# Sixteen columns instead of thirty-two through the small products of a GRU and a coupled oscillator network

## The chip, the cores and the metric

The kernel runs on the 8 cores of one Trainium2 chip. Each core computes 8 of the 64 sequences, with all weights of its own and no exchange between cores. The metric is the device time of the slowest core in microseconds (us).

## What is computed

A GRU runs over 64 time steps; its states are added to the input. That sum drives a FitzHugh-Nagumo network, which is integrated with one fourth-order Runge-Kutta step for each time step; its trace is added to the sum.

```python
def cell(h, x):                                   # GRU, D = 512
    gi = x @ W_ih + b_ih
    gh = h @ W_hh + b_hh
    i_r, i_z, i_n = jnp.split(gi, 3, axis=-1)
    h_r, h_z, h_n = jnp.split(gh, 3, axis=-1)
    r = jax.nn.sigmoid(i_r + h_r)
    z = jax.nn.sigmoid(i_z + h_z)
    n = jnp.tanh(i_n + r * h_n)
    return (1.0 - z) * n + z * h

def _derivative(q, p, drive, coupling, bias):     # four of these in a step
    i_couple = jnp.tanh(q) @ coupling.T           # 512 x 512
    dq = q - q ** 3 / 3.0 - p + drive + i_couple + bias
    dp = EPSILON * (q + ALPHA - BETA * p)
    return (dq, dp)

x = x + _L0_cond_ref(cond_2048, x, ...)           # GRU over T = 64
x = x + _L1_cond_ref(cond_2048, cond_2048, x, ...)  # RK4 over T = 64
```

## The kernel before

Features lie on the partitions: 512 features are KC = 4 tiles of 128, and the B = 8 sequences of a core are columns. Every float32 matrix is held as two float16 matrices, a high and a low part, and so is every moving vector. A product of two such pairs is the sum of low weights times the high part of the vector, high weights times its high part, and high weights times its low part.

**One product.** The moving tensors `hmov` (GRU state) and `mov` (tanh of the oscillator state) have a slot of SLOT columns for each tile of features (lines 83 to 88). With STREAM = 4 * B = 32, a slot is 56 columns: 24 of zeros, 8 of the high part (`HI`), 8 of the low part (`LO`), 16 of zeros. Low weights stream the columns 0 to 32 of it, so that the high part is the last 8; high weights stream the columns 24 to 56, so that both parts are at the front. The result goes into a slot of the same width in PSUM, whose columns at `HI` collect the two products with the high part and whose columns at `LO` collect the third; VectorE adds both, each with one instruction (`columns`, line 633). All other columns of the slot hold zeros that nobody reads.

**The coupling stages** (`stage`, line 282): 4 in a time step, each with 16 products with low weights, then 16 with high weights, by halves of the features, so that VectorE and ScalarE can start on a half: `add_low` and `next_q` read the sums, `tanh` makes the high half of the next stage's vector (line 446), `low_tanh` the low half (line 707). Each stage needs the one before.

**The recurrent sums** (`gru_sums`, line 258, products on lines 263 and 265): 32 products each for candidate, reset and update gate of the next time step. TensorE runs in the order in which the program lists its work, and the order is written out by hand (`two_steps`, line 364): fourth stage of a step, candidate sums, first stage, reset sums, second stage, update sums, third stage, and then the fourth stage of this step without anything between. The loop over two steps runs 2 times, then 12 times with `late_input_row` (line 251), then for the remaining steps without. `late_input_row` computes one row of the input gates of the second half of the sequence, with 256 columns a product (line 231): 9 products ahead of one fourth stage, 3 ahead of the next one.

**Ahead of the loop** the weights arrive by DMA, ScalarE and VectorE split them, and TensorE computes the input gates of the first half with 256, 64 and 192 columns a product.

Of the kernel before, what the change touches and what calls it, by code (L numbers as in the profile page):

```python
# [49 lines left out]
def gru_fhn(nc, x, cond, w_ih, w_hh, vecs_in, coupling, out):  # L50
    _, NX, KC, CX = x.shape
    B = cond.shape[2]
# [27 lines left out]

    STREAM = 4 * B
    AT_HI = STREAM - B
    AT_LO = STREAM
    SLOT = AT_HI + STREAM
    HI, LO = slice(AT_HI, AT_HI + B), slice(AT_LO, AT_LO + B)
    WITH_LOW_WEIGHTS, WITH_HIGH_WEIGHTS = slice(0, STREAM), slice(AT_HI, SLOT)

# [827 lines left out]
```

## Time and profile before

| | |
|---|---|
| median of 3 runs | 462.65 us (461.83 to 463.31) |
| profiled execution | 462.28 us, its span 460.4 us (slowest core; the others from 457.9) |
| TensorE, matmul | busy 409.7 us, 14,672 instructions |
| TensorE, weight load | busy 397.2 us, 14,672 instructions |
| VectorE | busy 430.3 us, 3,429 instructions |
| ScalarE | busy 294.7 us |
| GpSimd | busy 221.5 us |

How to read it: a matmul's printed duration holds its way through the array, of which much lies beside the next matmuls, so the pace of products is read from one start to the next. The granted clock of TensorE is given as a share of 2.4 GHz. The chain of work that ended last goes back from the last instruction, at each step to what released it. In the timeline, a count at the end of a row (x16) means consecutive instructions of one kind merged into a row, from the first start to the last end; what stands in brackets is the engine's idle time before it and who ended it. PE is TensorE's matmul, DVE VectorE, ACT ScalarE, POOL GpSimd.

### The profile page before, as it was taken

The page shows a single profiled execution, that of the slowest core. Times are in us where ns is not written, and L with a number is a line of the kernel's source. Part 1 is how long each engine was busy: PE and PEld are TensorE (multiplying, and loading weights), DVE is VectorE, ACT ScalarE, POOL GpSimd, SP SyncE. Part 2 cuts the span into 40 slices and gives each one's busy share as a digit, 9 for nine tenths or more (in the row PEclk, how much of TensorE's full clock was granted, in tenths as well). Part 3 has the DMA queues.
Part 4 walks back from the last instruction along what each step waited for, and adds up shares of the span by engine and source line. Part 5 has one row for each costly group of instructions (what it writes and reads, how often), then busy time and mean ns, then how long its engine had stood idle before and what let it go on. Part 6 is the DMA issues. An engine that isn't in the chain of part 4 may idle for free.

```text
span 460.4 us, 37349 instructions; the slowest of 8 cores (457.9 to 460.4 us)
## 1 busy us (share of the span) xinstructions
PE 409.7 (89%) x14672; PEld 397.2 (86%) x14672; DVE 430.3 (93%) x3429; ACT 294.7 (64%) x2043; POOL 221.5 (48%) x914
## 2 busy tenths in 40 slices
PE   0797898999999999999999889988898889988894
PEld 0697888999999999999998888988898888988894
DVE  2868999999999999999999999999999999999996
ACT  3786656666666666666666666666666666666663
POOL 0004665554455445544554555554554555555552
PEclk9998799999999999999999999999999999999996
DMA  6980000000000000000000000000000000000000
GB/s 150 327 258 4 6 6 0 6 14 1 2 1 13 1 1 1 1 14 1 1 1 17 2 1 1 1 14 1 1 1 12 1 1 1 1 14 1 1 1 14
DMA packets 5839, 10.27 MB, mean 22 GB/s; under 512 B 896, under 2 KB 1920, under 8 KB 5760
## 3 DMA queue, kind: packets, MB, share of 16 engines
q1 hardware_dynamic: 5760, 9.47, 6.9%
q14 instruction: 60, 0.49, 0.3%
q8 instruction: 19, 0.31, 0.3%
HBM read 8.42 MB, written 1.05 MB: 21 GB/s over the span
## 4 chain that ended last, share of the span: by engine, by line
PE 79%; DVE 7%; ACT 4%; SPq 3%; issue 3%; DMA 3%; POOL 0%; POOLq 0%; DVEq 0%
PE cur L289 45%; PE rn_b L265 11%; PE rn_b L263 11%; PE z_b L265 6%; PE z_b L263 5%; SPq L215 3%; ACT mov L446 3%; PE x_b L231 3%; DMA whh_raw<-in_w_hh 3%; DVE part L627 2%; DVE q L627 2%; DVE lin L627 1%; DVE mov L707 1%; ACT gi L406 0%; DVE w L627 0%
## 5 line engine op out<-in xcount | busy, mean ns | idle before, releaser
L289 PE MATMUL cur<-mov,cpl_lo 128*128 128x32 f16 x4096 | 143.1, 177 | 31.9 <-ACT mov L446 30.5
L289 PEld LDWEIGHTS cur<-mov,cpl_lo 128*128 128x128 f16 x4096 | 122.4, 96 | 39.9 <-ACT mov L446 37.9
L289 PE MATMUL cur<-mov,cpl_hi 128*128 128x32 f16 x4096 | 146.5, 177 | 1.2 <-DVE mov L707 1.2
L289 PEld LDWEIGHTS cur<-mov,cpl_hi 128*128 128x128 f16 x4096 | 125.2, 96 | 2.0 <-DVE mov L707 1.7
L263 PE MATMUL rn_b<-hmov,whh_lo 128*128 128x32 f16 x2048 | 118.5, 177 | 0.0
L265 PE MATMUL rn_b<-hmov,whh_hi 128*128 128x32 f16 x2048 | 118.5, 176 | 0.0
L446 ACT ACTIVATE mov<-q 128x16 f16<-128x16 f32 x384 | 79.6, 207 | 52.2 <-DVE q L627 52.2
L263 PEld LDWEIGHTS rn_b<-hmov,whh_lo 128*128 128x128 f16 x2048 | 108.4, 96 | 0.0
L265 PEld LDWEIGHTS rn_b<-hmov,whh_hi 128*128 128x128 f16 x2048 | 108.2, 95 | 0.0
L707 DVE TENSOR_TENSOR mov<-t,mov 128x16 f16<-128x16 f32 x512 | 91.2, 178 | 5.7
L627 DVE SCALAR_TENSOR_TENSOR part<-cur,base 128x16 f32<-128x16 f32 x512 | 86.4, 174 | 4.0 <-PE cur L289 1.0
L531 POOL TENSOR_TENSOR zs<-zs,zterm 128x32 f32<-128x32 f32 x192 | 48.3, 252 | 65.1 <-ACT zterm L395 65.0
L447 ACT ACTIVATE t<-q 128x16 f32<-128x16 f32 x384 | 76.6, 199 | 0.0
L263 PE MATMUL z_b<-hmov,whh_lo 128*128 128x32 f16 x1024 | 59.6, 177 | 0.6 <-issue 0.6
L446 ACT ACTIVATE mov<-qraw 128x16 f16<-128x16 f32 x128 | 26.6, 208 | 51.7 <-DVE qraw L627 51.7
L265 PE MATMUL z_b<-hmov,whh_hi 128*128 128x32 f16 x1024 | 59.6, 177 | 0.0
L627 DVE SCALAR_TENSOR_TENSOR q<-cur,part 128x16 f32<-128x16 f32 x384 | 58.8, 169 | 0.0
L263 PEld LDWEIGHTS z_b<-hmov,whh_lo 128*128 128x128 f16 x1024 | 54.4, 96 | 0.7 <-issue 0.7
L265 PEld LDWEIGHTS z_b<-hmov,whh_hi 128*128 128x128 f16 x1024 | 54.3, 96 | 0.0
L531 POOL TENSOR_TENSOR lin<-lin,lin_term 128x32 f32<-128x32 f32 x192 | 47.9, 250 | 9.7 <-DVE hn L627 0.4
L627 DVE SCALAR_TENSOR_TENSOR v<-sq,q 128x32 f32<-128x32 f32 x256 | 51.3, 200 | 0.0
L721 DVE TENSOR_TENSOR sq<-q 128x32 f32<-128x32 f32 x256 | 50.8, 198 | 0.0
(80 smaller groups left out, 808.2 us busy)
## 6 DMA issues: line engine op xcount, KB each, us to landing
wih_raw<-in_w_ih SPq DMA_DIRECT2D x12, 256.0 KB, 8.5
whh_raw<-in_w_hh SPq DMA_DIRECT2D x12, 256.0 KB, 9.7
xr<-in_x SPq DMA_DIRECT2D x2, 512.0 KB, 9.8
cpl_raw<-in_coupling SPq DMA_DIRECT2D x4, 256.0 KB, 11.8
out<-y SPq DMA_DIRECT2D x8, 128.0 KB, 2.1
vecs<-in_vecs SPq DMA_DIRECT2D x1, 14.0 KB, 2.1
h<-in_cond SPq DMA_DIRECT2D x1, 16.0 KB, 6.9
```

What stands on the lines that cost most here:

```text
L215: sp.dma_start(to[:, k, gate_features(gate)], source[k * P:(k + 1) * P, gate_features(gate)]).then_inc(arrived[gate][k], 16)
L231: last = nc.tensor.matmul(out_cols, wp, xp, start=start and k == e == 0, stop=False, skip_group_check=True)
L263: nc.tensor.matmul(slot[:, WITH_LOW_WEIGHTS], whh[1][:, k, m * P:(m + 1) * P], hmov[:, k, WITH_LOW_WEIGHTS], start=first and i == k == 0, ...
L265: last = nc.tensor.matmul(slot[:, WITH_HIGH_WEIGHTS], whh[0][:, k, m * P:(m + 1) * P], hmov[:, k, WITH_HIGH_WEIGHTS], start=False, stop=Fa ...
L289: return nc.tensor.matmul(slot[:, cols], wp[:, k, m * P:(m + 1) * P], t[:, k, cols], start=start, stop=False, skip_group_check=True)
L446: nc.scalar.activation(mov[n % 2][:, k0:k1, HI], src[:, k0:k1, :], ACT.Tanh).then_inc(th_done, 1)
L447: nc.scalar.activation(t32[:, k0:k1, :], src[:, k0:k1, :], ACT.Tanh).then_inc(t32_done, 1)
L531: return nc.gpsimd.tensor_tensor(flat(o), flat(a), flat(b), op)
L627: return nc.vector.scalar_tensor_tensor(out=o, in0=a, scalar=k, in1=b, op0=op0, op1=op1)
L707: nc.vector.tensor_tensor(mov[n % 2][:, k0:k1, LO], t32[:, k0:k1, :], mov[n % 2][:, k0:k1, HI], ALU.subtract).then_inc(tl_done, 1)
L721: nc.vector.tensor_tensor(flat(sq), flat(q[s]), flat(q[s]), ALU.mult).then_inc(sq_done, 1)
```

## The change

One constant: `STREAM` is 2 * B = 16 instead of 4 * B = 32. What follows from it are AT_HI = 8 (was 24), AT_LO = 16 (was 32) and SLOT = 24 (was 56). A slot is then 8 columns of zeros, 8 of the high part and 8 of the low part. Low weights stream the columns 0 to 16, high weights the columns 8 to 24. The slots in PSUM are 24 columns wide. The number of instructions on every engine, their order and their waits stay as they are.

```diff
-    STREAM = 4 * B
+    STREAM = 2 * B
     AT_HI = STREAM - B
     AT_LO = STREAM
     SLOT = AT_HI + STREAM
     HI, LO = slice(AT_HI, AT_HI + B), slice(AT_LO, AT_LO + B)
     WITH_LOW_WEIGHTS, WITH_HIGH_WEIGHTS = slice(0, STREAM), slice(AT_HI, SLOT)
```

## Rows read from the trace of the kernel before

**Rows 1.** The page: busy us, share of the span and instructions of each engine.

```profile
PE 409.7 (89%) x14672; PEld 397.2 (86%) x14672; DVE 430.3 (93%) x3429; ACT 294.7 (64%) x2043; POOL 221.5 (48%) x914
```

**Rows 2.** The page: shares of the chain that ended last, by line.

```profile
PE cur L289 45%; PE rn_b L265 11%; PE rn_b L263 11%; PE z_b L265 6%; PE z_b L263 5%; SPq L215 3%; ACT mov L446 3%; PE x_b L231 3%; DMA whh_raw<-in_w_hh 3%; DVE part L627 2%; DVE q L627 2%; DVE lin L627 1%; DVE mov L707 1%; ACT gi L406 0%; DVE w L627 0%
```

**Rows 3.** Groups by form, TensorE: busy us, mean ns | idle before.

```profile
L289 PE MATMUL cur<-mov,cpl_hi 128*128 128x32 f16 x4096 | 146.5, 177 | 1.2 <-DVE mov L707 1.2
L289 PE MATMUL cur<-mov,cpl_lo 128*128 128x32 f16 x4096 | 143.1, 177 | 31.9 <-ACT mov L446 30.5 <-DVE cpl_lo L627 1.3
L263 PE MATMUL rn_b<-hmov,whh_lo 128*128 128x32 f16 x2048 | 118.5, 177 | 0.0
L265 PE MATMUL rn_b<-hmov,whh_hi 128*128 128x32 f16 x2048 | 118.5, 176 | 0.0
```

**Rows 4.** Timeline (start us, us long): first and last of 32 candidate products.

```profile
269.30 0.18 PE L263 MATMUL rn_b<-hmov,whh_lo 128*128 128x32 f16 x1
...
270.07 0.18 PE L265 MATMUL rn_b<-hmov,whh_hi 128*128 128x32 f16 x1
```

**Rows 5.** Chain in order of time (start us, us): two successive fourth stages.

```profile
268.42 1.03 PE cur L289 x32
...
274.89 1.03 PE cur L289 x32
```

**Rows 6.** Timeline: a third stage, and what follows until the fourth.

```profile
273.24 0.20 ACT L446 ACTIVATE mov<-q 128x16 f16<-128x16 f32 x1
...
273.33 0.55 PE L289 MATMUL cur<-mov,cpl_lo 128*128 128x32 f16 x16
...
273.74 0.55 PE L289 MATMUL cur<-mov,cpl_hi 128*128 128x32 f16 x16
...
274.34 0.17 DVE L627 SCALAR_TENSOR_TENSOR part<-cur,base 128x16 f32<-128x16 f32 x1
...
274.89 0.21 PE L289 MATMUL cur<-mov,cpl_lo 128*128 128x32 f16 x2 [0.60 <-ACT mov L446]
```

**Rows 7.** Timeline: nine late input products, first one and the stage behind.

```profile
129.90 0.27 PE L231 MATMUL x_b<-xhi,wih_hi 128*128 128x256 f16 x1
...
130.88 0.55 PE L289 MATMUL cur<-mov,cpl_lo 128*128 128x32 f16 x16
```

**Rows 8.** Timeline: first and last of 48 products of 64 columns.

```profile
28.31 0.19 PE L231 MATMUL cur<-xhi,wih_hi 128*128 128x64 f16 x1
...
29.68 0.19 PE L231 MATMUL cur<-xhi,wih_lo 128*128 128x64 f16 x1
```

**Rows 9.** Stretches: length, busy us (products) PE, PEld, DVE, ACT, POOL, granted clock, DMA.

```profile
46.00:49.20 3.20, 3.20 (x123) 3.20 (x123) 3.11 (x27) 1.88 (x14) 1.95 (x10) 0.50 0.02 5
...
240.00:300.00 60.00, 54.95 (x2097) 53.85 (x2093) 58.84 (x493) 38.75 (x287) 31.47 (x133) 1.00 0.02 4
...
450.00:453.00 3.00, 1.81 (x60) 1.60 (x56) 2.87 (x23) 1.62 (x14) 1.59 (x7) 0.86 0.00 0
453.00:456.00 3.00, 2.07 (x64) 1.86 (x64) 2.35 (x20) 1.28 (x11) 0.96 (x4) 0.50 0.02 5
```

**Rows 10.** Timeline at a granted clock of 0.50: 32 reset products.

```profile
46.24 0.19 PE L263 MATMUL rn_b<-hmov,whh_lo 128*128 128x32 f16 x1
...
47.07 0.19 PE L265 MATMUL rn_b<-hmov,whh_hi 128*128 128x32 f16 x1
```

**Rows 11.** Timeline of the kernel's first products: two, nine apart.

```profile
14.32 0.42 PE L231 MATMUL x_b<-xhi,wih_lo 128*128 128x256 f16 x1
...
16.24 0.42 PE L231 MATMUL x_b<-xhi,wih_lo 128*128 128x256 f16 x1
```

**Rows 12.** Timeline at 0.50: last 16 products of a stage, their reader.

```profile
41.86 0.59 PE L289 MATMUL cur<-mov,cpl_hi 128*128 128x32 f16 x16
...
42.48 0.17 DVE L627 SCALAR_TENSOR_TENSOR part<-cur,base 128x16 f32<-128x16 f32 x1
```

## The prediction

> **What bounds the kernel now.** I read the engine shares first: VectorE is busy for 93% of the span and TensorE for 89% [rows 1]. A share does not say which of the two sets the end, so the chain that ended last comes next. It gives the coupling products alone 45% and the reset and candidate sums 22% [rows 2]. TensorE therefore sets most of the pace.
>
> The groups by form show what it does there. There are 4,096 low and 4,096 high coupling products, and 2,048 products on each of the two lines of the reset and candidate sums [rows 3]. Lines 263 and 265 add 1,024 each for the update gate, so there are 14,336 products of 32 columns. That is 224 in each of the 64 steps. Their printed duration of 177 ns is mostly pipeline and is not their price. The price is the time from one start to the next: the 32 products of one candidate sum start between 269.30 and 270.07 us, 31 gaps in 0.77 us, or **25 ns each** [rows 4].
>
> One step takes 274.89 - 268.42 = 6.47 us [rows 5]. Its 224 products need 224 x 25 ns = 5.60 us. The rest is almost all in one place. Three of the four coupling stages of a step have recurrent sums ahead of them, which cover the way from the finished sums through VectorE and ScalarE back to TensorE. There TensorE is later than its data, though only just: the second half's tanh ends at 273.44, and its first product starts 8 x 25 ns after 273.33, at 273.53, so 0.09 us later [rows 6]. Ahead of the fourth stage nothing is queued. The last 16 products of the stage before start from 273.74, the last of them at 274.11. The sum's reader on VectorE starts at 274.34 and the next stage at 274.89: TensorE issues nothing new for 0.75 us (the 0.60 in the row's brackets counts from the printed end of the last product) [rows 6].
>
> **What the change does, part by part.**
>
> *Columns.* Every product streams 16 columns in place of 32; the number of products, of weight loads and of waits stays as it is. Is a column on the path? At the full clock the answer can be read from wider products. Nine 256-column products start between 129.90 and 130.88 us, 109 ns each [rows 7]; 64-column ones start between 28.31 and 29.68 us, 47 gaps, 29 ns each [rows 8]. That is 80 ns for 192 columns, or 0.416 ns a column. On this line 32 columns would take 16 ns, and they take 25. So 32 columns are already under a floor that does not come from columns, and 16 stay on it. **At the full clock the term is 0**, with 25 ns as the upper end. If there were no floor it would be 9 ns; the row at 32 columns speaks against that.
>
> *The end of a stage.* The last product of a stage streams 16 columns less, 6.7 ns at 0.416 ns a column. Only the uncovered link feels it: 64 x 6.7 ns = 0.4 us at most, and less where VectorE's queue is what the reader waits for. At the half clock (below) 16 columns take as long as 32 do now, and the gain is 0.
>
> *The clock.* TensorE's clock has two levels here, 2.4 GHz (granted 1.00) and 1.2 GHz (0.50). In the steady steps 1.00 is granted, with 2,097 products in 60 us. In the last steps, when no recurrent sums are left, TensorE starts 60 products in the 3 us from 450 on; from 453 to 456 the clock is at 0.50, though the products keep coming [rows 9]. Near 46 us, after the waits of the start, it was at 0.50 for some microseconds too. The changed kernel still starts about 105 products in 3 us, but with 16 columns each: 1,680 columns, where the 60 products ahead of the fall at the end had 1,920. So through the whole loop it streams less than this kernel did just before it lost the clock. I take it that **the clock falls to 1.2 GHz soon after the loop begins, and stays there for most of it**.
>
> The Trainium skill, TensorE: Matmul & The Clock Gate, section "What's actually happening", says that "the default state is throttled, and activity releases the throttle"; read as how steadily instructions keep the engine occupied, that speaks for a clock that holds, as in the second rival. The end of this trace, with products in every stage and 0.50 granted, speaks against that reading.
>
> *What the lower clock costs.* (a) The products. At 0.50, the 32 products of a reset sum start between 46.24 and 47.07 us, 26.8 ns each [rows 10]. For 256 columns the first products of the kernel show the lower pace, 9 gaps from 14.32 to 16.24 us, 213 ns each [rows 11] (the record of the clock starts only later; the pace, half of 109 ns, tells the level). 213 ns / 256 = 0.833 ns a column, which is 26.7 ns for 32: at this level 32 columns are the bound. 16 columns would be 13.3 ns, again under the floor. The trace does not show the floor at the lower level. It is at most 26.7 ns, the pace of 32 columns, and nothing shows less than 25. I take 25, since the rows at both levels together fit the larger of a fixed 25 ns and the columns' time. Then (a) is 0. At the other end it is 224 x 1.67 ns = 0.37 us a step, all on the path as TensorE is late in three links of four, and for 62 steps **23 us**.
>
> The same page, section "Weight-path perf modes", puts a fast load of a full weight at 128/4 = 32 cycles in theory; as an estimate from that, 32 cycles at 1.2 GHz are 26.7 ns. By that rule a weight load and not the columns would set the pace, the upper end would hold, and the sum would be the one of the first rival.
>
> (b) The link at the end of a stage. At 0.50 the reader starts 42.48 - 41.86 = 0.62 us after the first of the last 16 products [rows 12]; at 1.00 it is 0.60 [rows 6], and 15 gaps of 1.67 ns are 0.025 of it. The link does not depend on the clock but for the columns: 0.
>
> (c) **The late input rows.** Twelve times, in steps of the first half, a row of the second half's input gates is computed: nine 256-column products in one uncovered link and three in the next one. The nine start over 0.98 us now [rows 7] and replace the 0.75 us of idle time, so they reach past it by 0.23. At 213 ns they take 1.92 us, so 0.94 us more, all on the path. The three go from 0.33 to 0.64 us and still fit under 0.75. That is 12 x 0.94 = **11.3 us**. Should TensorE get its full clock back for some of them, because they stream many columns themselves, it is less; 6 us for half of them is the lower bound that I keep.
>
> *Smaller zeros and slots.* The three fills with zeros shrink and the slots in PSUM lie closer. The fills stand at the start, under the weights' transfers; the readers fetch the same number of elements. Both 0.
>
> *Sum.* The profiled execution took 462.28 us (span 460.4 and 1.9 around it), beside a median of 462.65. Columns 0, stage ends 0, products at the lower clock 0 (to +23), late rows +11.3 (from +6): 462.3 + 11.3 = **473.6 us**.
>
> **Rivals.**
>
> 1. *The clock falls and the products slow down.* The pace of 16 columns at 1.2 GHz is 26.7 ns, as that of 32: 473.6 + 23.1 = 496.7 us. For it: no row shows a faster start at this clock. Against it: 26.7 is just what 32 columns cost, so columns explain that row without a second cause.
>
> 2. *The clock holds.* The engine receives as many instructions as before, and only the stage ends are left: 462.3 - 0.4 = 461.9 us, no change that can be measured. For it: the loop never lost the clock for long with 2,097 products in 60 us. Against it: the fall at the end, with more columns.
>
> 3. *Faster.* The 25 ns are not a floor; half the columns bring down the pace at the full clock. Place: the three covered links and their sums. VectorE's answers are 0.09 us ahead of TensorE there, so no more than 3 x 0.09 = 0.27 us a step can come out before the data are late instead: 62 x 0.27 = 17 us, 445 us. It decides from the point where the clock holds and the pace falls below about 23 ns. Against it: 32 columns stand 9 ns above the line of the wider products.
>
> 4. *The change doesn't do what it says*: a product could still stream zeros on both sides. The slices follow from STREAM, so low-weight products take the columns from 0 to 16 and high-weight ones from 8 to 24. I give this no weight of its own.
>
> **How the numbers follow.** Forecast 0.50, first rival 0.34, second 0.08, third 0.04; 0.04 is left for something slower that I do not see. The time predicted is that of the forecast, 473.6 us. The range reaches from 467 (half of the late rows at the full clock, and a little gained elsewhere) to 498 (first rival, and a microsecond for its steps' start); it leaves out the second and third rival, 0.12, and part of the rest. A measurement of this kernel can tell about 0.3% from no change. Faster by more: third rival, 0.04. Within 0.3%: second rival, 0.08. Slower: 0.88.
>
> **What would show it.** The granted clock of the steady steps: near 0.50 from some 40 us on. The start-to-start time of a recurrent sum's products: 25 ns is the forecast, 26.7 the first rival, under 23 with a full clock the third. A step without late rows: 6.47 us in the forecast, 6.84 in the first rival. The nine late products: 1.92 us in place of 0.98. The forecast is wrong from its base if 1.00 is granted through the loop; it is wrong in size if the stages' links grow, so that the 0.75 us of idle time becomes longer at the lower clock.

## The result, and the profile after

The changed kernel takes **489.92 us** (median of 4 runs, 489.0 to 490.5), the kernel before 462.37 beside it: a ratio of 1.059, 95% interval 1.057 to 1.062. It is 27.5 us slower. The time lies in the range, 467 to 498, only because the range reached up to the first rival: the forecast of 473.6 had 11.3 us of the loss.

The page of the kernel after: span, busy time by engine, granted clock in 40 slices, and the chain that ended last by engine and line.

```profile
span 488.2 us, 37349 instructions; the slowest of 8 cores (485.3 to 488.2 us)
...
PE 443.2 (91%) x14672; PEld 423.1 (87%) x14672; DVE 438.5 (90%) x3429; ACT 293.9 (60%) x2043; POOL 224.8 (46%) x914
...
PEclk9985555556655655556655555555555555555555
...
PE 83%; DVE 6%; SPq 3%; ACT 3%; DMA 2%; issue 2%; POOL 0%; POOLq 0%; DVEq 0%
PE cur L289 44%; PE rn_b L263 11%; PE rn_b L265 11%; PE x_b L231 6%; PE z_b L263 5%; PE z_b L265 5%; SPq L215 3%; DMA whh_raw<-in_w_hh 2%; ACT mov L446 2%; DVE part L627 2%; DVE q L627 1%; DVE mov L707 1%; DVE lin L627 1%; ACT gi L406 0%; DVE w L627 0%
```

TensorE is the busier of the two engines now, VectorE fell from 93% to 90% [rows 1]. The late input rows (x_b, line 231) have 6% of the chain, where they had 3% [rows 2]. The clock is at 5 or 6 tenths for nearly the whole loop.

Stretches of the kernel after, columns as in [rows 9].

```profile
25.00:30.00 5.00, 5.00 (x123) 4.64 (x122) 4.40 (x7) 3.58 (x7) 0.00 (x0) 0.81 1.01 330
44.00:80.00 36.00, 32.28 (x1130) 31.20 (x1127) 34.92 (x268) 21.96 (x160) 22.61 (x82) 0.50 0.02 4
110.30:113.50 3.20, 3.20 (x134) 3.20 (x132) 3.09 (x27) 2.34 (x19) 1.99 (x9) 1.00 0.01 3
114.00:120.00 6.00, 6.00 (x204) 5.49 (x202) 5.80 (x49) 3.95 (x28) 2.87 (x12) 0.50 0.00 0
300.00:360.00 60.00, 54.64 (x1988) 53.82 (x1986) 57.67 (x470) 36.84 (x276) 30.03 (x124) 0.50 0.01 3
```

From 300 to 360 us TensorE is busy for 91% of the time with 1,988 products, and 0.50 is granted; the kernel before had 1.00 with 2,097 products [rows 9]. In the first half the clock comes back for a few microseconds at a time, behind late input rows, as from 110 to 113 us.

Timeline of the kernel after (start us, us long): pairs of 256-column products early on, of reset products at 1.00, of late rows at 0.50, then the end of a step at 0.50.

```profile
24.52 0.30 PE L231 MATMUL cur<-xhi,wih_lo 128*128 128x256 f16 x1
...
25.70 0.31 PE L231 MATMUL cur<-xhi,wih_lo 128*128 128x256 f16 x1
...
111.51 0.17 PE L263 MATMUL rn_b<-hmov,whh_lo 128*128 128x16 f16 x1
...
111.91 0.17 PE L263 MATMUL rn_b<-hmov,whh_lo 128*128 128x16 f16 x1
...
135.86 0.37 PE L231 MATMUL x_b<-xhi,wih_hi 128*128 128x256 f16 x1
...
137.73 0.62 PE L289 MATMUL cur<-mov,cpl_lo 128*128 128x16 f16 x16
...
300.46 0.57 PE L289 MATMUL cur<-mov,cpl_hi 128*128 128x16 f16 x16
...
301.07 0.17 DVE L627 SCALAR_TENSOR_TENSOR part<-cur,base 128x16 f32<-128x16 f32 x1
...
301.63 0.60 PE L289 MATMUL cur<-mov,cpl_lo 128*128 128x16 f16 x16 [0.60 <-ACT mov L446]
...
302.53 0.17 PE L263 MATMUL rn_b<-hmov,whh_lo 128*128 128x16 f16 x1
...
303.36 0.17 PE L265 MATMUL rn_b<-hmov,whh_hi 128*128 128x16 f16 x1
```

At 0.50, the 32 products of a candidate sum start from 302.53 to 303.36: 31 gaps, **26.8 ns** each, where it was 25 [rows 4]. At 1.00 the same 16 columns start 16 gaps apart in 111.91 - 111.51 = 0.40 us, 25 ns. The late rows take 1.87 us from their first product to the stage behind them, where they took 0.98 [rows 7].

Chain of the kernel after in order of time (start us, us): the nine late products of the first and of the twelfth pair of steps, then two successive fourth stages, and a first stage.

```profile
92.37 1.93 PE x_b L231 x9
...
252.51 1.93 PE x_b L231 x9
...
281.33 1.05 PE cur L289 x32
...
288.10 1.05 PE cur L289 x32
...
303.53 0.85 PE cur L289 x32
```

The same view of the kernel before, for the late products and a first stage, which did not stand among its rows.

```profile
90.47 0.99 PE x_b L231 x9
...
235.31 0.99 PE x_b L231 x9
...
270.25 0.83 PE cur L289 x32
```

A step without late rows takes 288.10 - 281.33 = 6.77 us, before 6.47 [rows 5]: +0.30. A pair of steps with late rows takes (252.51 - 92.37) / 11 = 14.56 us, before (235.31 - 90.47) / 11 = 13.17: +1.39. Twelve such pairs give 16.7 us and the other 38 of 62 steps 11.4, together 28.1 us of the 27.5 measured.

### The profile page after: what moved, and what is told of

Read it like the earlier page. It is cut to its first block, busy times and chain, and to the rows that moved or that the text cites. A ratio compares the mean times of both kernels' runs of the same rounds, so it can differ in the third digit from the quotient of the medians.

```text
span 488.2 us, 37349 instructions; the slowest of 8 cores (485.3 to 488.2 us)
## 1 busy us (share of the span) xinstructions
PE 443.2 (91%) x14672; PEld 423.1 (87%) x14672; DVE 438.5 (90%) x3429; ACT 293.9 (60%) x2043; POOL 224.8 (46%) x914
## 4 chain that ended last, share of the span: by engine, by line
PE 83%; DVE 6%; SPq 3%; ACT 3%; DMA 2%; issue 2%; POOL 0%; POOLq 0%; DVEq 0%
PE cur L289 44%; PE rn_b L263 11%; PE rn_b L265 11%; PE x_b L231 6%; PE z_b L263 5%; PE z_b L265 5%; SPq L215 3%; DMA whh_raw<-in_w_hh 2%; ACT mov L446 2%; DVE part L627 2%; DVE q L627 1%; DVE mov L707 1%; DVE lin L627 1%; ACT gi L406 0%; DVE w L627 0%
## 5 line engine op out<-in xcount | busy, mean ns | idle before, releaser
L289 PE MATMUL cur<-mov,cpl_lo 128*128 128x16 f16 x4096 | 148.2, 174 | 26.7 <-ACT mov L446 25.6
L289 PEld LDWEIGHTS cur<-mov,cpl_lo 128*128 128x128 f16 x4096 | 130.8, 104 | 37.5 <-ACT mov L446 34.8
L289 PE MATMUL cur<-mov,cpl_hi 128*128 128x16 f16 x4096 | 148.7, 174 | 1.0 <-DVE mov L707 1.0
L289 PEld LDWEIGHTS cur<-mov,cpl_hi 128*128 128x128 f16 x4096 | 130.4, 104 | 1.7 <-DVE mov L707 1.4
L263 PE MATMUL rn_b<-hmov,whh_lo 128*128 128x16 f16 x2048 | 123.7, 174 | 0.0
L265 PE MATMUL rn_b<-hmov,whh_hi 128*128 128x16 f16 x2048 | 123.7, 173 | 0.0
L263 PEld LDWEIGHTS rn_b<-hmov,whh_lo 128*128 128x128 f16 x2048 | 114.9, 103 | 0.0
L265 PEld LDWEIGHTS rn_b<-hmov,whh_hi 128*128 128x128 f16 x2048 | 114.9, 103 | 0.0
L263 PE MATMUL z_b<-hmov,whh_lo 128*128 128x16 f16 x1024 | 62.4, 174 | 0.2 <-DVE whh_lo L627 0.2
L265 PE MATMUL z_b<-hmov,whh_hi 128*128 128x16 f16 x1024 | 62.3, 174 | 0.0
```

The lines of the kernel that those rows point to most:

```text
L263: nc.tensor.matmul(slot[:, WITH_LOW_WEIGHTS], whh[1][:, k, m * P:(m + 1) * P], hmov[:, k, WITH_LOW_WEIGHTS], start=first and i == k == 0, ...
L265: last = nc.tensor.matmul(slot[:, WITH_HIGH_WEIGHTS], whh[0][:, k, m * P:(m + 1) * P], hmov[:, k, WITH_HIGH_WEIGHTS], start=False, stop=Fa ...
L289: return nc.tensor.matmul(slot[:, cols], wp[:, k, m * P:(m + 1) * P], t[:, k, cols], start=start, stop=False, skip_group_check=True)
```

## Experiments

The theory after the result (A): the columns act through TensorE's clock alone. At 1.2 GHz these products, with full weights of 128 columns, do not start closer than 26.7 ns however few columns they stream, and late rows take twice their time. Its rival: narrow products, or the closer slots, cost something themselves.

**Coupling products of 48 columns, recurrent sums of 16.** The recurrent sums are as in the changed kernel; the coupling products stream more.

```diff
-    STREAM = 2 * B
+    STREAM = 6 * B
...
+    G_STREAM = 2 * B
+    G_AT_HI = G_STREAM - B
+    G_SLOT = G_AT_HI + G_STREAM
...
-        hmov = sb("hmov", [P, KC, SLOT], F16)
+        hmov = sb("hmov", [P, KC, G_SLOT], F16)
```

> Coupling products stream 48 columns, recurrent sums 16 as in the changed kernel (8 of zeros, slots of 24 in PSUM). Theory A (the loss comes from TensorE's clock and from nothing else of the narrow products): the engine streams 128 x 48 + 96 x 16 = 7,680 columns a step against 7,168 before, the clock stays at 1.00 in the loop, every product starts 25 ns after the one before, and the time is that of the kernel before, 462 us, within 2 us. Theory B (narrow products or close slots cost something themselves): 96 of the 224 products of a step still have it, so 96/224 of 27.5 us, 474 us.

Measured: 464.28 us beside 462.42, ratio 1.006 (1.003 to 1.010); three of the five runs took 464.2 to 464.3 and two 467.9 to 468.0. The profile is of one of 467.92. Span and mean granted clock of three of its cores:

```profile
core 0: 463.3 us, clock 0.987
core 1: 458.9 us, clock 1.000
...
core 5: 466.1 us, clock 0.971
```

By the median 25 of the 27.5 us are gone, although 6,144 products still have 16 columns and close slots. The six cores other than 0 and 5 end between 458.5 and 460.3 us, as those of the kernel before did. What is left, 1.9 us by the median and more in this execution, lies on cores that lost the clock for a while, core 5 after the waits of the start: 0.59 was granted to it from 40 to 60 us and 0.76 from 60 to 80. There products of 48 columns are dearer: most of its coupling products between 44 and 56 us start 40 ns apart, which is 48 x 0.833. Theory B, 474 us, is out.

**No zeros at all.**

```diff
-    STREAM = 2 * B
-    AT_HI = STREAM - B
-    AT_LO = STREAM
-    SLOT = AT_HI + STREAM
+    AT_HI = 0
+    AT_LO = B
+    SLOT = 2 * B
...
-    WITH_LOW_WEIGHTS, WITH_HIGH_WEIGHTS = slice(0, STREAM), slice(AT_HI, SLOT)
+    WITH_LOW_WEIGHTS, WITH_HIGH_WEIGHTS = slice(0, B), slice(0, SLOT)
```

> No zeros at all: 8 columns with low weights, 16 with high weights, slots of 16. Theory A (lower clock, where something that does not depend on the columns sets a pace of 26.7 ns): the same 490 us as the changed kernel, within 1.5 us, granted clock near 0.5, and starts still 26.7 ns apart. Theory B (each column taken away costs): a quarter of the columns goes again, so slower by some 10 us, 500 us. Theory C (26.7 ns at the lower clock still has a part of the columns in it): 112 of 224 products a step get faster, by up to 1.7 ns each, up to 12 us less, 478 us.

Measured: 491.05 us, ratio 1.063 (1.061 to 1.064). Two successive fourth stages in its chain:

```profile
403.91 1.05 PE cur L288 x32
410.68 1.05 PE cur L288 x32
```

A step takes 6.77 us, as with 16 columns, so 8 columns in place of 16 in half of the products bring nothing and cost nothing at the lower clock. Theories B (500) and C (478) are out. The microsecond above the changed kernel goes with the clock: 0.54 on every core, without the short returns, where the changed kernel has 0.55 to 0.57.

**The late rows without their width.** They stream 16 of 256 columns, so most of the second half's input gates are left out.

```diff
-                input_row(x_b[0][:, 0:CX], 1, lambda k: wih[0][:, k, bass.ds(m * P, P)],
-                          lambda k: wih[1][:, k, bass.ds(m * P, P)], True, features=features)
+                input_row(x_b[0][:, 0:2 * B], 1, lambda k: wih[0][:, k, bass.ds(m * P, P)],
+                          lambda k: wih[1][:, k, bass.ds(m * P, P)], True, slice(0, 2 * B), features)
```

> The changed kernel, but the late input rows stream 16 of their 256 columns, so that the input gates of the second half of the sequence are not all computed. Theory A (two parts: 0.295 us for each of about 62 steps by the slower pace, and 0.81 us for each of 12 pairs of steps by the late rows at half the pace): a pair of steps with late rows takes 13.53 us as any other at this clock, against 14.56, so 12 x 1.03 = 12 us less than the changed kernel, 478 us, and the short returns of the full clock in the first half are gone. Theory B (the late rows do no harm of their own, the pace of products is everything): 490 us less only 2 or 3 us, 487 us.

Measured: 477.49 us, ratio 1.033 (1.031 to 1.035), 12.4 us less than the changed kernel. In its chain, fourth stages two steps apart in the first half, where the late rows are:

```profile
105.92 1.06 PE cur L289 x32
...
119.47 1.06 PE cur L289 x32
```

A pair takes 13.55 us now, 119.47 - 105.92. The 12.4 us are the late rows' whole price at the lower clock. At the full one they cost 12 x 0.23 = 2.8 us, by the prediction's own sum and by the chain before (13.17 - 2 x 6.47 = 0.23), so 9.6 us come from their doubling, net of the short returns of the clock. The other 18 us of the loss belong to the pace of 26.7 ns.

**The pace measured by itself.** Series of products behind the last stage of the changed kernel, into a bank that nobody reads.

```diff
+            def series(cols, features=P, n=32):
+
+                for j in range(n):
+                    nc.tensor.matmul(x_b[1][0:features, 0:cols], wih[0][:, j % KC, 0:features], xhi[:, 0, j % KC, 0:cols],
+                                     start=True, stop=True, skip_group_check=True)
+
+            KINDS = ((8, P), (16, P), (24, P), (16, 64), (16, 32), (16, 16), (32, P))
```

> The changed kernel with series of 32 products each behind its last stage, into a bank that nobody reads: first at the lower clock with 8, 16 and 24 columns and 128 weight columns, then 16 columns with 64, 32 and 16 weight columns, then 32 columns; 64 wide products; then the same kinds again between wide products, at the full clock. Theory A (the weight load sets 26.7 ns at the lower clock): 8, 16, 24 and 32 columns all start 26.7 ns apart at the lower clock and 25 ns apart at the full one, and another number of weight columns changes the pace at the lower clock while 16 columns stay. Theory B (a fixed part and the columns): 8 columns start earlier than 24, by 13 ns at most. Theory C (neither: a fixed pace of the sequencer that follows the array's clock a little): 26.7 ns whatever the columns and the weights. The time of this kernel says nothing else; it is some 15 us longer by the added work.

Measured: 518.18 us. All products of the series stand on one line, which the timeline merges into one row, so their single starts were averaged: at the lower clock 26.7 ns for 8, 16 and 24 columns, 27.3 for 32; with 16 columns and 64, 32 and 16 weight columns 54, 27.4 and 25.0. At the full clock 25.0 to 25.4 ns for all but 64 weight columns, 32.4. Theory B, with 8 columns earlier than 24, and theory C, one pace whatever the weights, are out. The next run shows this by rows.

**Each series on a line of its own**, 48 products long, and bare weight loads ahead of them.

```diff
+            for j in range(48):
+                nc.tensor.ldweights(wih[0][:, j % KC, 0:P])
+            for j in range(48):
+                nc.tensor.matmul(*product(j, 8, 128), start=True, stop=True, skip_group_check=True)
+            for j in range(48):
+                nc.tensor.matmul(*product(j, 16, 128), start=True, stop=True, skip_group_check=True)
...
```

> The same series again behind the changed kernel's last stage, 48 products each and each on a line of its own, and ahead of them 48 weight loads with no product at all. Theory A (the fast load of 128 weight columns takes 32 cycles of the array's clock, 26.7 ns at 1.2 GHz and 13.3 at 2.4): bare loads and products of 8, 16, 24 and 32 columns all 26.7 ns apart at the lower clock, 16 columns with 16 weight columns 25 ns; at the full clock 25 ns for all of these, the bare loads 25 or less. Theory B (a pace of the whole load and product pair that follows the clock): the bare loads start well under 26.7 ns apart at the lower clock. The time says nothing else.

Measured: 530.91 us. Its timeline, TensorE's products: each row is a series, from its first start to the end of its last product. 128*64 means 64 weight columns, 128x16 means 16 streamed columns. The first seven ran at a granted clock of 0.50, the last five at 1.00.

```profile
486.66 1.44 PE L396 MATMUL x_b<-xhi,wih_hi 128*128 128x8 f16 x48 [2.07 <-issue]
487.96 1.43 PE L398 MATMUL x_b<-xhi,wih_hi 128*128 128x16 f16 x48
489.24 1.43 PE L400 MATMUL x_b<-xhi,wih_hi 128*128 128x24 f16 x48
490.60 2.73 PE L402 MATMUL x_b<-xhi,wih_hi 128*64 128x16 f16 x48
493.26 1.45 PE L404 MATMUL x_b<-xhi,wih_hi 128*32 128x16 f16 x48
494.56 1.35 PE L406 MATMUL x_b<-xhi,wih_hi 128*16 128x16 f16 x48
495.84 1.46 PE L408 MATMUL x_b<-xhi,wih_hi 128*128 128x32 f16 x48
...
512.74 1.35 PE L422 MATMUL x_b<-xhi,wih_hi 128*128 128x24 f16 x48
...
515.35 1.69 PE L426 MATMUL x_b<-xhi,wih_hi 128*64 128x16 f16 x48
...
521.09 1.35 PE L434 MATMUL x_b<-xhi,wih_hi 128*16 128x16 f16 x48
...
523.69 1.35 PE L438 MATMUL x_b<-xhi,wih_hi 128*128 128x32 f16 x48
...
526.20 1.36 PE L442 MATMUL x_b<-xhi,wih_hi 128*128 128x48 f16 x48
```

Take off the last product's own duration, 0.17 to 0.19 us (0.20 with 64 weight columns), and divide by 47 gaps. At the lower clock 8, 16, 24 and 32 columns give 27.0, 26.8, 26.6 and 27.0 ns: the streamed columns do not matter. With 16 columns kept, 64 weight columns give 54 ns, 32 give 27 and 16 give 25.1: **the weight columns do**. At the full clock 24, 32 and 48 columns and 16 weight columns all give 25 ns, and 64 weight columns 32. The series of 16 columns that was meant for the full clock ran at 0.50; for 16 columns the pace at 1.00 is the one of the run before, 25.1 ns. Fewer weight columns also mean fewer output rows, and no run holds those apart; but output rows cannot explain that 64 weight columns are slower than 128.

The Trainium skill, TensorE: Matmul & The Clock Gate, section "Weight-path perf modes", lets a fast load work on full weights of 128 columns only and gives it 128/4 = 32 cycles in theory. It puts that figure beside 8-bit floats, and the weights here are 16-bit floats; taken for them all the same, as an estimate, full weights need 32 / 1.2 = 26.7 ns at the lower clock. The section "LDWEIGHTS (loading the stationary operand)" of the same page of the Trainium skill puts a load, in ns, at its weight columns / 1.2, as an estimate 53.3 ns for 64. The rows at the lower clock agree with both, 26.8 and 54; at the full clock 64 weight columns took 32 ns, and there the second figure does not hold.

The bare loads answer to neither theory of this run. On the weight load's own rows they are 48 in 2.30 us at the lower clock and 48 in 1.98 at the full one, 47 and 40 ns apart, slower than with a product behind each:

```profile
484.41 2.30 PEld L394 LDWEIGHTS <-wih_hi 128*128 128x128 f16 x48
...
504.66 1.98 PEld L412 LDWEIGHTS <-wih_hi 128*128 128x128 f16 x48
```

So the price of a load by itself stays open; what is shown is the pace of load and product together, and that it goes with the weight's width.

**Between 16 and 32 columns.** One line: `STREAM = 3 * B`.

> 24 columns in every product, half of the way. Theory A (the time follows the clock, not the columns): the engine streams 3/4 of the columns of the kernel before; where 0.50 is granted a step takes 6.77 us and where 1.00 is granted 6.47, so that the time is 462.4 + 27.5 x (1 - c) / 0.44 for a mean granted clock c on the slowest core; I expect c between 0.55 and 0.75 and 478 to 490 us. Theory B (half of the columns taken away, half of the loss): 476 us with whatever clock.

Measured: 477.58 us, ratio 1.031 (1.028 to 1.033). Stretches of its slowest core, with a mean granted clock of 0.70:

```profile
80.00:250.00 170.00, 164.85 (x5743) 158.48 (x5740) 159.79 (x1325) 107.86 (x787) 84.45 (x351) 0.85 0.01 4
250.00:455.00 205.00, 187.09 (x6836) 184.16 (x6833) 197.65 (x1614) 126.62 (x946) 103.69 (x426) 0.58 0.01 4
...
300.00:360.00 60.00, 54.62 (x1989) 53.75 (x1986) 57.75 (x472) 37.03 (x278) 29.91 (x123) 0.53 0.01 3
```

The time by itself does not decide. It lies just under the 478 to 490 us expected by theory A, and theory B's 476 us is nearer than theory A's sum for 0.70, 462.4 + 27.5 x 0.30 / 0.44 = 481 us. The trace shows why A's sum is too high: the full clock fell mainly on the first half (0.85 against 0.58), where each pair of steps is worth 1.39 us and not 0.60. An estimate made after the run takes the halves apart, with 0.56 and 0.50 granted to the changed kernel in the same two stretches: 16.7 x 0.15 / 0.44 + 11.4 x 0.42 / 0.50 = 15.3 us, 477.7 us in all. From 300 to 360 us, at 0.53 and with half as many columns again, it has as many products as the changed kernel, 1,989 and 1,988: there the columns bring nothing.

**More columns.** One line: `STREAM = 36`, with slots of 64 columns.

> 36 columns in every product (28 of zeros on one side, 64 columns a slot, which fills the bank). Theory A (25 ns is the pace of a product at the full clock as long as its columns take less; the columns matter through the clock alone): 25 ns from start to start, clock 1.00 in the loop and less often 0.50 after the waits of the start, 462 us, within 1 us of the kernel before. Theory B (each column costs some time of its own, and the narrow kernel lost it elsewhere): 4 more columns at 0.416 ns for 14,336 products, 24 us more, 486 us.

Measured: 463.45 us beside 462.83, ratio 1.0007 (0.9993 to 1.0020). A stretch of its slowest core:

```profile
300.00:360.00 60.00, 54.51 (x2078) 53.46 (x2074) 58.81 (x492) 38.70 (x287) 31.43 (x131) 1.00 0.02 6
```

No difference, so 25 ns is a floor also from the other side, and theory B (486) is out. Nothing run here beats the kernel before.

## Why the prediction was wrong in size

*The clock* was forecast right: 0.50 from some 40 us on for most of the loop, against the second rival. The experiments bear out that it was the columns: with 48 in the coupling products, or 36 in all, and the same instructions, it held. The prediction quotes "activity releases the throttle" from the Trainium skill, TensorE: Matmul & The Clock Gate, section "What's actually happening". The trace speaks against reading this as a matter of how steadily products come: with TensorE busy at 91% the clock stayed low.

*Columns at the full clock, 0:* right. 16 columns start 25 ns apart at 1.00, as 32 and 48 do.

*Products at the lower clock, 0:* **this is the step that failed.** I took 25 ns, "since the rows at both levels together fit the larger of a fixed 25 ns and the columns' time". The rows at the lower clock held 32 columns alone, and there the columns' time, 26.7 ns, hides any other bound up to its own size. One was there: 26.7 ns again, which goes with the width of the weights and not with the columns. This term, put at 0, measures 62 x 0.30 = 18.6 us. The first rival had the pace, and the measured pace decides for it. The estimate that the prediction took from the Trainium skill, TensorE: Matmul & The Clock Gate, section "Weight-path perf modes", gave the same 26.7 ns, from a figure that stands there beside 8-bit floats. That the load alone sets the pace is not shown.

*The first rival's size.* It gave 0.37 us a step and 496.7 us. A step lost 0.30, as TensorE had small pauses inside its stages, and slower products fill them; that these are waits for VectorE's low halves is read from their place. The fourth stage took 269.30 - 268.42 = 0.88 us for 0.80 us of products [rows 4, 5] and takes 302.53 - 301.63 = 0.90 for 0.85; the first stage took 0.83 and takes 0.85, with no pause. That is 0.03 us each. "All on the path" was too much.

*The end of a stage, 0:* right. The reader starts 301.07 - 300.46 = 0.61 us after the first of the last 16 products, before 0.60 [rows 6]; the last of them starts at 300.86, and the uncovered link is 301.63 - 300.86 - 0.03 = 0.74 us without a new product, before 0.75.

*Late rows, +11.3 us:* right in mechanism, and near in size. The doubling is 1.93 - 0.99 = 0.94 us a pair, as forecast. All nine late products ran at the lower clock in all twelve pairs (1.93 us in the chain). The net is 9.6 us, since some of the steps behind them got the full clock back.

## What to carry to other kernels

Columns that cost nothing may still pay for the clock: before zeros are cut from small products, ask what the granted clock will do, and price every other user of the engine, wide products above all, at both levels. A bound read at one level does not show what lies below it: when a row sits exactly on the line of one cause, other causes up to that size are open, and the value belongs between the two ends. Small products with full weights cost 25 ns here at the full clock with 16 columns as with 48, so there their number and not their width is what to cut.

## What the runs showed of the hardware

- At the lower clock a product with 64 weight columns takes 54 ns, twice that of one with 128, and 32 against 25 at the full clock. Weights of 32 and of 16 columns are no slower than full ones: 27 and 25 ns at the lower clock.
- Weight loads without products are 47 ns apart at the lower clock and 40 at the full one, slower than load and product together (26.7 and 25).
- Zeros that are streamed along can hold the clock: the same instructions with 16 columns take 489.92 us at a mean clock of 0.56, and with 32 columns 462.37 at 0.98.
- The kernel after was granted 0.81 for a while in its opening, between two levels: from 25 to 30 us on all eight cores, with 256-column products 131 ns apart on the slowest (1.18 us for nine gaps from 24.52). The Trainium skill, TensorE: Matmul & The Clock Gate, section "Seeing it yourself", tells of a limiter that takes a die to 13/16 when three or more of its cores run dense matmuls; 13/16 is 0.81, and all eight cores run them there. The trace agrees with the level. But the kernel before runs the same opening on all eight cores, and each was granted 1.00 from 25 to 30 us, as were those of the run without zeros. So it is not the narrow products, and what brought it in this one execution stays open. It costs little: the first coupling stage starts at 35.0 to 37.2 us on the eight cores, and at 34.7 to 36.9 before.
